# Storing the mixed spectrum with its columns doubled, in place of doubling them after the load

**Profiler page.** One profiled execution on the slowest core, in us unless ns is written; L12 is line 12 of the kernel. 1 busy time (PEld: TensorE's weight loads), 2 busy tenths in 40 slices (PEclk: granted clock), 3 DMA queues, 4 the chain that ended last, 5 costly groups with the idle time before them and its releaser, 6 DMA issues. The chain is left out here.

```text
span 2175.8 us, 63281 instructions
## 1 busy us (share of the span) xinstructions
PE 1485.3 (68%) x25430; PEld 1072.8 (49%) x25430; DVE 1758.1 (81%) x2753; ACT 1299.0 (60%) x1187; POOL 743.9 (34%) x308
## 2 busy tenths in 40 slices
PE   0046655766666666444876888788888888778876
PEld 0046655666665665344874444444444444444442
DVE  7699989989898995111238999799898989989986
ACT  1577777777677784011224766566666756657765
POOL 0078878878787885000002101121110211121000
PEclk9977778767677777555797999899999989999998
DMA  7975656556565655787237999999999999999999
GB/s 310 363 246 195 204 191 201 179 188 203 196 204 175 201 203 187 222 299 266 72 126 173 305 321 322 293 304 328 293 313 296 333 283 311 323 286 321 330 322 280
DMA packets 193971, 552.99 MB, mean 254 GB/s; under 512 B 34720, under 2 KB 69664, under 8 KB 157856
## 3 DMA queue, kind: packets, MB, share of 16 engines
q1 hardware_dynamic: 164000, 405.61, 59.7%
q10 hardware_dynamic: 29696, 143.31, 18.9%
HBM read 346.56 MB, written 168.96 MB: 237 GB/s over the span
## 5 line engine op out<-in xcount | busy, mean ns | idle before, releaser
L429 POOL TENSOR_TENSOR g_lo<-x_or_w,g_hi 128x2048 f16<-128x2048 f32 x128 | 519.6, 4081 | 0.6 <-DVE g_hi L370 0.6
L1170 PE MATMUL c_ps<-whole,taps 128*32 128x512 bf16 x3120 | 417.8, 398 | 96.8 <-DMA split<-whole 89.4
L1170 PE MATMUL c_ps<-split,taps 128*32 128x512 bf16 (+2 forms) x3168 | 418.2, 391 | 0.0
L1031 DVE SCALAR_TENSOR_TENSOR y<-w_ps,out_scale,y 128x512 f32<-128x512 f32 x512 | 359.1, 739 | 67.6 <-PE w_ps L1142 55.5
L940 POOL TENSOR_TENSOR zin<-z_raw,nothing 128x1024 f16<-128x1024 f16 (+1 forms) x45 | 149.0, 3336 | 720.0 <-DMA z_raw<-zfreq 720.0
L1083 ACT ACTIVATE whole<-y,cut_now 128x2048 bf16<-128x2048 f32 x128 | 256.7, 2005 | 220.5 <-DVE y L1031 153.2
L1089 ACT ACTIVATE act_out<-c_ps,bn_shift,inv 128x1024 f32<-128x1024 f32 x256 | 305.6, 1195 | 108.5 <-PE c_ps L1170 74.7
L1038 DVE SCALAR_TENSOR_TENSOR y<-act_out,cols,y 128x1024 f32<-128x1024 f32 x256 | 340.6, 1331 | 22.3 <-ACT act_out L1089 13.8
L1142 PE MATMUL w_ps<-iw,zrow 128*128 128x256 f16 (+1 forms) x2048 | 297.3, 286 | 46.1 <-issue 29.3
L524 PE MATMUL y_ps<-bh,g_hi 128*128 128x68 f16 x4096 | 300.3, 225 | 40.7 <-issue 24.0
L341 DVE BATCH_NORM_STATS2 st<-x_or_w 128x6 f32<-128x512 f32 x512 | 309.6, 677 | 10.7 <-DMA x_or_w<-x 10.1
(11 more groups left out here) (78 smaller groups left out, 1850.1 us busy)
## 6 DMA issues: line engine op xcount, KB each, us to landing
x_or_w<-x SPq DMA_DIRECT2D x128, 1024.0 KB, 5.3
y<-x SPq DMA_DIRECT2D x512, 256.0 KB, 6.7
out<-y ACTq DMA_DIRECT2D x512, 256.0 KB, 6.6
x_or_w<-w_pairs SPq DMA_DIRECT2D x64, 512.0 KB, 7.2
split<-whole SPq DMA_DIRECT2D x96, 258.0 KB, 8.5
s<-spec SPq DMA_DIRECT2D x64, 260.0 KB, 4.6
wt<-w SPq DMA_DIRECT2D x8, 2048.0 KB, 22.8
w_pairs<-w_piece SPq DMA_DIRECT2D x16, 1024.0 KB, 4.1
```

Source lines behind the costliest of these rows:

```text
L429: nc.gpsimd.tensor_tensor(g_lo[:, k % 2, half_of(h), :], xin[:, k, half_of(h), :], g_hi[:, k % 2, half_of(h), :], ALU.subtract).then_inc(l ...
L1031: nc.vector.scalar_tensor_tensor(out=s, in0=w_ps[q % 2][:, :, :], scalar=out_scale[:, :], in1=s, op0=ALU.mult, op1=ALU.add).then_inc(y_don ...
L1170: ins = nc.tensor.matmul(c_ps[q][32 * r:32 * r + 32, to:to + m, :], taps[lanes, r, kx, :], tile[lanes, b:b + m, kx:kx + W], start=kx == 0, ...
```

**Timings so far.**

| what | value |
|---|---|
| median of 3 runs | 2172.28 us (2166.0 to 2178.11) |
| profiled execution, own time | 2177.82 us |
| profiled execution, span | 2175.8 us |
| DVE busy | 1758.1 us (81%) |
| PE busy | 1485.3 us (68%) |
| ACT busy | 1299.0 us (60%) |
| POOL busy | 743.9 us (34%) |
| HBM read, written | 346.56 MB, 168.96 MB |
| turn of the spectrum | about 1054 to 1137 us |
| inverse stage | about 1137 us to the end |
| DMA from 1180 to 2160 us | 302.65 MB, mean 309 GB/s |

**Reference program.**

```python
# layer 0: x = x + conv0(groupnorm(x))
X = dht2d(gn(x)); Xc = kept 64 x 64 frequencies; Xrc = the same of the flipped X
total = einsum('bixy,ioxy->boxy', (Xc + Xrc) / 2, w) + einsum('bixy,ioxy->boxy', (Xc - Xrc) / 2, flip(w))
x = x + dht2d(pad(total)) / (256 * 256) + bias
# layer 1: x = x + relu(batchnorm(conv3x3(sign(groupnorm(x)), sign(w1))))
```

**Change tried.** In the turn, two copies of DVE per image fill the columns beyond the first 32, and SP stores all 64 columns of each half. The inverse stage loads them straight into `zin`; `z_raw`, the additions of zero on POOL and the first copies on DVE are gone, and the loads wait for the transform over the height of the image that had the buffer.

```diff
-            zf = sb("zf", [128, 2, 2, C, 33], F16)
+            zf = sb("zf", [128, 2, 2, C, 64], F16)
...
-                        (lambda l: zf[lower, i, l, :, 32], v_ps[i][lower, 8, 0, :], 1024 / ROOT2[0]),
+                        (lambda l: zf[lower, i, l, :, 63], v_ps[i][lower, 8, 0, :], 1024 / ROOT2[0]),
...
-                            sp.wait_ge(z_lo, 3 * (2 * j + i) + 3)
+                            sp.wait_ge(z_twice, 2 * (2 * j + i) + 2)
...
-                    for i in range(2):
-                        ins = nc.vector.memset(zf[64:128, i, :, :, 32], 0.0)
-                    ins.then_inc(spare_set, 1)
-                    dve.wait_ge(spare_set, 1)
+                        dve.wait_ge(z_lo, 3 * b + 3)
+
+                        for lanes, to, of, m in ((slice(0, 64), 32, 1, 31), (slice(64, 128), 32, 0, 32)):
+                            nc.vector.tensor_copy(zf[lanes, i, :, :, to:to + m].rearrange("p l c m -> p (l c) m"),
+                                                  zf[lanes, i, :, :, of:of + m].rearrange("p l c m -> p (l c) m")).then_inc(z_twice, 1)
...
-                    if wait and isinstance(j, int) and j == 1 and i == 0:
-                        sp.wait_ge(z_first, 3)
-                    elif wait:
-                        sp.wait_ge(z_spread, 3 * (2 * j + i - 2))
+                    if wait:
+                        sp.wait_ge(dft_h, CHUNKS * (2 * j + i - 1))
...
-                            sp.dma_start(z_raw[at:at + 64, i, part, :, :].rearrange("p c m -> p (c m)"), zfreq[2 * j + i, of, l, :]).then_inc(z_in[i], 16)
+                            sp.dma_start(zin[at:at + 64, i, part, :, :].rearrange("p c m -> p (c m)"), zfreq[2 * j + i, of, l, :]).then_inc(z_in[i], 16)
...
-                def spread(j, i, wait):
-
-                    pool.wait_ge(z_in[i], 64 * (j + 1))
-                    if wait:
-                        pool.wait_ge(dft_h, CHUNKS * (2 * j + i - 1))
-                    for part, to, of in doubled:
-                        m = part.stop - part.start
-                        nc.gpsimd.tensor_tensor(zin[:, i, part, :, to:to + 32].rearrange("p s c m -> p (s c) m"),
-                                                z_raw[:, i, part, :, of:of + 32].rearrange("p s c m -> p (s c) m"),
-                                                nothing[:, :].unsqueeze(1).to_broadcast((128, m * C, 32)), ALU.add).then_inc(z_spread, 1)
...
-                dve.wait_ge(z_in[0], 64)
-                for part, to, of in doubled:
-                    nc.vector.tensor_copy(zin[:, 0, part, :, to:to + 32].rearrange("p s c m -> p (s c) m"),
-                                          z_raw[:, 0, part, :, of:of + 32].rearrange("p s c m -> p (s c) m")).then_inc(z_first, 1)
...
-                    if k == 0 and (isinstance(j, int) and j == i == 0):
-                        pe.wait_ge(z_first, 3)
-                    elif k == 0:
-                        pe.wait_ge(z_spread, 3 * (2 * j + i))
+                    if k == 0:
+                        pe.wait_ge(z_in[i], 64 * (j + 1))
...
-    zfreq = nc.dram_tensor("zfreq", [NB, 128, 2, 33 * C], F16).ap()
+    zfreq = nc.dram_tensor("zfreq", [NB, 128, 2, 64 * C], F16).ap()
```

More of the change, by code:

```diff
@@ L706, in mix_stage @@
             sem = lambda n: ctx.enter_context(nc.semaphore(n))
-            zf = sb("zf", [128, 2, 2, C, 33], F16)
+            zf = sb("zf", [128, 2, 2, C, 64], F16)
             v_ps = [ctx.enter_context(nc.psum_tensor(f"v_ps{i}", [128, 16, 4, C], F32)) for i in range(2)]
             turned = sem("rows_turned")
-            z_hi, z_lo, spare_set = sem("z_hi"), sem("z_lo"), sem("spare_set")
+            z_hi, z_lo, z_twice = sem("z_hi"), sem("z_lo"), sem("z_twice")
             stored = [sem(f"z_stored{i}") for i in range(2)]
@@ L807, in inverse_stage @@
         iw = sb("iw", [128, 2, W], F16)
-        z_raw = sb("z_raw", [128, 2, 2, C, 33], F16)
         zin = sb("zin", [128, 2, 2, C, 64], F16)
@@ L824, in inverse_stage @@
         half_r = sb("half_r", [128, 1])
-        nothing = sb("nothing", [128, 32], F16)
         tmp = sb("tmp", [128, 1])
@@ L838, in inverse_stage @@
         first_ps = (h_ps, c_ps[0], c_ps[1])
-        z_first = sem("z_first")
         consts_in, setup, taps_set, bias_avg, cut_set = sem("inv_consts_in"), sem("setup"), sem("taps_set"), sem("bias_avg"), sem("cut_set")
@@ L844, in inverse_stage @@
         out_done = [sem(f"out_done{k}") for k in range(CHUNKS)]
-        dft_h, z_hi, z_lo, z_spread = sem("inv_dft_h"), sem("zrow_hi"), sem("zrow_lo"), sem("z_spread")
+        dft_h, z_hi, z_lo = sem("inv_dft_h"), sem("zrow_hi"), sem("zrow_lo")
         copied, raised = sem("copied"), [sem(f"raised{i}") for i in range(RING)]
@@ L855, in inverse_stage @@
         run = pipeline(CHUNKS, JOBS, 5)
-        doubled = ((slice(0, 2), 0, 0), (slice(0, 1), 32, 1), (slice(1, 2), 32, 0))
         def z_with(j, i, k):
@@ L931, in _ @@
             def _(pool):
-                def spread(j, i, wait):
-                    pool.wait_ge(z_in[i], 64 * (j + 1))
-                    if wait:
-                        pool.wait_ge(dft_h, CHUNKS * (2 * j + i - 1))
-                    for part, to, of in doubled:
-                        m = part.stop - part.start
-                        nc.gpsimd.tensor_tensor(zin[:, i, part, :, to:to + 32].rearrange("p s c m -> p (s c) m"),
-                                                z_raw[:, i, part, :, of:of + 32].rearrange("p s c m -> p (s c) m"),
-                                                nothing[:, :].unsqueeze(1).to_broadcast((128, m * C, 32)), ALU.add).then_inc(z_spread, 1)
[L944 to L951, removed]
                 pool.wait_ge(setup, 6)
                 nc.gpsimd.tensor_tensor(root[:, :], tmp[:, :], half_r[:, :], ALU.pow).then_inc(rooted, 1)
-                pool.wait_ge(rooted, 2)
-                spread(0, 1, False)
-                run(pool, step)
             @block.vector
@@ L999, in set_cuts @@
                 def set_cuts():
-                    dve.wait_ge(rooted, 2)
+                    dve.wait_ge(rooted, 1)
                     in_turn(nc.vector.tensor_tensor(inv[:, :], cols[:, 1:2], root[:, :], ALU.mult))
```

**Effect.** Run time went up by 1.3%.

The changed kernel takes 2200.9 us (median; 2193.23 to 2203.02) against 2170.52 us, a ratio of 1.0132 with a 95% interval of 1.0098 to 1.0165: slower by some 29 us. On a second chip it was 1.0105 (1.0080 to 1.0130). The profiled execution took 2203.02 us, with a span of 2201.2 us.

The account below looks back on a forecast made before the run. The prediction took DVE to bound the inverse stage and summed -46 - 7 + 12 + 5 = -36 us, or 2136 us. It forecast 2138 us, with a range of 2112 to 2178 us.

Parts of the forecast that it names:

- DVE bounds the inverse stage: Inverse stage: DVE, busy 58.64 of 61 us in one image against PE's 50.77, sets the pace.
- 46 us of DVE time freed by removing POOL's additions: Inverse stage: 3.3 us of DVE saved in each of fourteen images, 46 us, all on the path.
- a single collision of 3.3 us: Inverse stage: the DVE addition at L1038 takes 4.61 us during POOL's additions, 1.28 us without; 3.3 us removed per image.
- 7 us at the stage's start: Start of inverse stage: POOL's 7.66 us fall within the 11.63 us of tap copies; an estimated 7 us less.
- 5 us in the turn of the spectrum: Turn: only the last image and the longer wait for stored buffers show, an estimated 5 us added.
- 12 us for the bytes, half of 23: Inverse stage loads: half a megabyte more over fourteen loads, 23 us without DMA slack; half counted, 12 us added.
- the rival: Inverse stage: DMA engines are the true limit, DVE's 46 us become waits, giving 2193 us; slower by over 0.5%: 0.11.

**Why the prediction was wrong.**

The main cause: the change nearly doubles a load in a stage that waits on transfers, not on DVE. With the 64 columns loaded as 33 again, all else as changed, the kernel took 2172.8 us, 0.9977 (0.9956 to 0.9999) of the time before; with them it takes 1.0132 (1.0098 to 1.0165). That is 28 us by the medians, 28 to 34 by the ratios on two chips, for 14 x 0.51 MB. Of it, 11 to 15 us stay when the four loads are issued one in each of four steps; the rest goes, so it is the price of the way in which they were issued.

- **DVE bounds the inverse stage: the step that failed.** It was read from DVE being busy 58.64 of 61 us in one image, with a DMA share of 1.02 beside it, and made all that DVE was spared a gain. From 1200 to 2100 us DVE was busy 92% of the time, and the DMA share was 1.00. With POOL's additions put back on the changed kernel, two groups of DVE worked 28.4 us longer and the ratio was 1.0118 (1.0067 to 1.0168), as without them. Without them and with the 64 columns loaded as 33 again, DVE worked 27.8 us less in these groups than in the kernel before, and at most 10 us were won. Its waits from 1195 to 2150 us rose there from 76.1 to 99.8 us: most of its saved time turned into waits. In the changed kernel they were 119.2 us. In the profile before, signs of this were there: SP's queue waited 341 us for stores of the output to land, 86 times, and PE 89 us for the shifted rows that the convolution needs.

```profile
SPq L900 <- DMA out<-y: 341.1, 86, 10.9
...
PE c_ps L1170 <- DMA split<-whole: 89.4, 53, 4.7
...
DVE y L1031 <- DMA y<-x: 10.8, 10, 3.8
```

- **46 us of DVE time freed by removing POOL's additions: mis-sized.** It was 14 times a single collision of 3.3 us. The groups' busy times before and after tell 13.7 us for the second residual sum and 13.9 us for the row copies, 27.6 us, or 2.0 us per image. The Trainium skill, "GPSIMD Engine Reference", section "8. Key points", says that POOL shares its SBUF interfaces with VectorE and contends with DVE instructions in a two-port mode or with two SBUF inputs. The trace agrees: the sum with two inputs in SBUF fell from 1331 to 1278 ns and the SBUF copy from 791 to 683 ns, while the sum that reads PSUM stayed at 739 to 740 ns. In which mode the copy ran, no trace here shows.
- **7 us at the stage's start: nearly right.** It was to come from the copies of the convolution's taps, which POOL's additions had overlapped. They fell from 11.63 to 4.67 us and the first sum with `x` came 4.6 us earlier in the inverse stage.
- **5 us in the turn of the spectrum, for two more DVE copies and larger stores: right in size.** It lengthened by 3.7 us; the two new copies took 1.46 us per image, and ACT waited for stored buffers in the later images.
- **12 us for the bytes, half of 23: too little, for a reason named as the rival.** The half was taken because DVE's undisturbed steps did not wait for data. That was nearly true, 10.8 us of waits for `x` before, and decided nothing, since others waited for data: SP for stores, PE for shifted rows. The rival, that the DMA engines are the limit, gave 2193 us; 2200.9 and 2193.1 us were measured on two chips. Its mechanism was the right one, but that its 23 us for the bytes come so near is in part luck: with the loads spread the bytes cost 11 to 15 us, and it had no term for the burst.
- **What no step held: the burst.** The same bytes, one of the four loads in each of four steps, took 2183.8 us, 1.0045 (1.0017 to 1.0074), and DVE's waits for `x` fell from 40.0 to 1.4 us. So about 17 of the 28 us (13 to 19 by the ratios) were the price of one megabyte issued at once among loads that others wait for, and about 11 (15 by the ratios) what the bytes cost with the loads spread (2183.8 against 2172.8 us). Four loads at once, but behind the load of `x`, took 2200.0 us; the waits for `x` went, and DVE waited for PE instead.

Nearly all transfers here go through the queues of SP and ACT, and together these have the engines' whole time: 62.3% and 37.4% from 1195 to 2185 us in the changed kernel, the two other queues 0.7%. The Trainium skill, "Trainium Kernel Development and Optimization", section "Key Constraints", says that DMAs issued from the several engines' queues all run on the same 16 DMA engines and interleave; the trace agrees as far as these shares go, one queue having more than half of the 16 engines' time and the other most of the rest.

What stays open is by which way the burst slows the rest: by the time in which SP is held at issuing, or by the engines' own order of packets. In the loop SP's issues of these loads took 72 us in the changed kernel, 68 us before, and 55 us with the four loads behind the load of `x`, which was no faster; that speaks against the first. But with the loads spread over four steps they took only 39 us, so it is not excluded. Neither way was tried by itself, nor whether a burst that delays no shifted rows would cost anything.

**What to carry to other kernels.**

Before counting a relief of the busiest engine, look whether the stage's transfers leave any slack. Here a DMA share of 1.0, a queue that waited 341 us for stores to land, and long transfers in the chain of waits stood beside a DVE busy 92% of the time, and it was the transfers that set the pace. In this stage, moving work into wider stored data was paid for with transfer time, even with the loads spread. Where a large load has a whole image's time to arrive, try issuing it in pieces among the urgent ones, and measure: here it was worth 13 to 19 us without a byte less.

**What the runs showed of the hardware that was not expected.**

- A DMA share near 1.0 does not fix a rate: from 1200 to 2100 us the engines moved 310 GB/s with four loads at once and 318 GB/s with the same loads spread, at shares of 1.01 and 1.00, and 311 GB/s without these loads at all, also at 1.00; each figure is from one profiled execution.
- Issuing a DMA is not of constant length: one issue of the spectrum's loads on SP took 468 ns at the least, 911 ns in the median and 3060 ns at the most in the changed kernel. With the loads spread over four steps the median was 526 ns.
- A DVE copy within 64 partitions took 754 ns in the mean for 1984 elements of f16 from column 1 and 694 ns for 2048 from column 0. The undisturbed row copy of 2048 bf16 elements took 683 ns.
